# Conv1 of an attention and convolution chain: one product over 97 rows, or two over the halves of the array

### What does this kernel compute?

```python
xn = (xe - bn_mean) * (bn_gamma * rsqrt(bn_var + BN_EPS)) + bn_beta
q, k, v = split(xn @ w_qkv + b_qkv, 3)            # q, k less their mean over channels
q2 = l2n(q*q / (sum(q*q, axis=2) + 1e-7), axis=2)
k2 = l2n(k*k / (sum(k*k, axis=2) + 1e-7), axis=1)
t2 = einsum('bnc,bcd->bnd', q2, einsum('bnc,bnd->bcd', k2, v)) / sqrt(N)
attn = (v + t2) @ w_ln + b_ln
y = leaky_relu(conv1x1(concat([attn, shortcut]), w1) + b1, 0.2)     # Conv1: 96 -> 96
y = leaky_relu(conv3x3(y, w2, 'SAME') + b2, 0.2)                    # Conv2
y = conv1x1(y, w3) + b3 + shortcut
# then L1 (relu, 3x3 depthwise, 1x1), L2 (routed experts, expand to 192,
# 3x3 depthwise, project to 48), L3 (as L1)
```

### What was edited?

`xq` holds q² alone, for even and odd tokens together (partitions 0 to 47 and 64 to 111), so there are four groups of transposes and copies instead of eight. Conv1 of an even and an odd row group is four products: q² with `w1_q` and x with `w1_x`, each on the lower and the upper row half, x being read from `xcm`. They go to four banks in turn instead of two. `q2` is a tile of its own; x is loaded into it for the turn that makes `xcm`, and a second time into `tok` for the sums. The gather, `gt`, `gm`, `rk` and the weights are made for both halves; `mixed` moves into `dwa`, `gt` and `gm` into `xq`; the order of the expansions and of the loads changes with it.

```diff
-Q_AT, X_AT, ONE_AT, K_AT, TOK = 0, C, 2 * C, 2 * C + 1, 3 * C + 1
+X_AT, ONE_AT, K_AT, TOK = 0, C, C + 1, 2 * C + 1
-X_LOADS, XT_LOADS, STORES = STEP, 2 * STEP, 2 * STEP
+X_LOADS, XT_LOADS, STORES = 2 * STEP, 2 * STEP, 2 * STEP
-        w1_cur = sb("w1_cur", [C2 + 1, C2])
+        w1_q, w1_x = sb("w1_q", [P2, C2]), sb("w1_x", [P2 + 1, C2])
-        xq = sb("xq", [C2 + 1, 2, BANK])
+        q2 = sb("q2", [128, RUN, P2])
+        xq = sb("xq", [P2, 2, BANK])
+        gt, gm = xq[0:SUMS, 0, 0:P2], xq[0:SUMS, 0, 128:128 + P2]
+        mixed = dwa_flat[:, 2 * RUN * C:2 * RUN * C + 2 * C]
-        ring_c = Ring(banks[4:6], [(y1_max, CHUNKS, n + 1) for n in range(CHUNKS)]
+        ring_c = Ring(banks[4:6], [(y1_max, CHUNKS, n + 1) for n in (4, 5)]
+        def conv1_bank(k):
+            return banks[4 + 2 * (k // 2 % 2) + k % 2]
-        expand_beside = {7: (), 8: (9, 10, 11), **{k: (k + 2,) for k in range(7)}}
+        expand_beside = ((2,), (3, 4), (5, 6), (7, 8), (9, 10, 11))
...
         def load_x(sp, image):
             src = x_rows(image)
+            for par in range(2):
+                for j in range(STEP):
+                    dst = columns(tok[j * W:(j + 1) * W, :, :, :], par * TOK + X_AT, [[2 * TOK, RUN], [1, C]])
+                    sp.dma_start(dst, src[par, j]).then_inc(x_loaded, 16)
+        def load_xt(sp, image):
+            src = x_rows(image)
             wait(sp, conv2_done, CHUNKS * image)
-            for at, of, landed in ((TOK + X_AT - ODD_AT, 0, xt_loaded), (TOK + X_AT, 1, xt_loaded), (X_AT, 0, x_loaded)):
...
+                    dst = q2[j * W:(j + 1) * W, :, par * ODD_AT:par * ODD_AT + C]
+                    sp.dma_start(dst, src[par, j]).then_inc(xt_loaded, 16)
...
             def iteration(f, attn, back):
                 beside_l1(sp, f, (0, 1))
                 if attn is not None:
+                    load_xt(sp, attn)
+                beside_l1(sp, f, (2, 3))
+                if attn is not None:
                     load_x(sp, attn)
-                beside_l1(sp, f, (2, 3))
...
-                nc.tensor.matmul(ring_a.bank(A_G)[0:SUMS, 128:128 + C], gs[:, :], twin[:, :], start=True, stop=True).then_inc(gt_done, 1)
+                nc.tensor.matmul(ring_a.bank(A_G)[0:SUMS, 128:128 + P2], gs[:, :], twin[:, :], start=True, stop=True).then_inc(gt_done, 1)
...
             def conv1(image, f):
+                for j in range(PCHUNKS + 1):
+                    units = expand_beside[j] if f is not None else ()
+                    if j < PCHUNKS:
+                        if j == 0:
+                            pe.wait_ge(q_scaled, image + 1)
+                        bank = ring_a.take(pe, image, A_XQ + j)
+                        for m in range(4):
+                            last = nc.tensor.transpose(bank[0:P2, m * 128:(m + 1) * 128], q2[:, 4 * j + m, :], ident[:, :])
+                        last.then_inc(xqt_done, 1)
+                    for n in units[:1]:
+                        expand(f, n)
+                    if j > 0:
+                        conv1_pair(image, f, j - 1)
+                    for n in units[1:]:
+                        expand(f, n)
+            def conv1_pair(image, f, j):
+                if j == 0:
+                    pe.wait_ge(w1_ready, image + 1)
+                    for par in range(2):
+                        ring_c.take(pe, image, C_1 + par)
+                    if f is not None:
+                        after(pe, outc_ready, PCHUNKS * f)
+                elif j == 1:
+                    if f is not None:
+                        after(pe, ot_ready, 4 * f)
+                else:
+                    pe.wait_ge(y1_max, CHUNKS * image + 2 * (j - 1))
+                pe.wait_ge(xq_ready, PCHUNKS * image + j + 1)
+                pixels = slice(j * BANK, (j + 1) * BANK)
+                for par, at in enumerate((0, ODD_AT)):
+                    nc.tensor.matmul(conv1_bank(2 * j + par)[0:C2, :], w1_q[at:at + C, :], xq[at:at + C, j % 2, :],
+                                     start=True, stop=False)
+                for par, at in enumerate((0, ODD_AT)):
+                    nc.tensor.matmul(conv1_bank(2 * j + par)[0:C2, :], w1_x[at:at + C + 1, :], xcm[at:at + C + 1, pixels],
+                                     start=False, stop=True).then_inc(conv1_done, 1)
...
             def conv1_slope(image, f):
+                for j in range(PCHUNKS + 1):
+                    units = expand_beside[j] if f is not None else ()
+                    if j < PCHUNKS:
+                        act.wait_ge(xqt_done, PCHUNKS * image + j + 1)
+                        if j >= 2:
+                            act.wait_ge(conv1_done, CHUNKS * image + 2 * (j - 1))
+                        nc.scalar.activation(xq[:, j % 2, :], ring_a.bank(A_XQ + j)[0:P2, :], ACT.Copy).then_inc(xq_ready, 1)
+                    elif f is not None:
...
                         first_tap(f, 0)
+                    for n in units[:1]:
+                        if n >= 4:
+                            h1a_rows(f, n)
+                    for k in (2 * j - 1, 2 * j) if j > 0 else ():
                         act.wait_ge(conv1_done, CHUNKS * image + k)
...
-                        nc.scalar.activation(y1[:, (k - 1) % Y1_BUFFERS, :], ring_c.bank(C_1 + k - 1)[0:C2, :], ACT.Copy, scale=SLOPE)\
+                        nc.scalar.activation(y1[:, (k - 1) % Y1_BUFFERS, :], conv1_bank(k - 1)[0:C2, :], ACT.Copy, scale=SLOPE)\
                             .then_inc(y1_slope, 1)
-                    for n in expand_beside[k][k == CHUNKS:] if f is not None else ():
+                    for n in units[1:]:
                         if n >= 4:
                             h1a_rows(f, n)
```

More of the change, by code:

```diff
@@ L278, in conv_chain_kernel @@
                       + [(gt_ready, 2, 2), (w1_ready, 1, 1)]
-                      + [(xq_ready, CHUNKS, n + 1) for n in range(CHUNKS)])
+                      + [(xq_ready, PCHUNKS, n + 1) for n in range(PCHUNKS)])
         B_W3, B_L1, B_RW, B_HALO, B_E = 0, (4, 5, 6, 7), 8, 9, 10
@@ L371, in dyn_of, with mixed_of @@
             return dyn_last if image is LAST else dyn[:, :]
+        def mixed_of(image):
+            return tok_flat[:, 1280:1280 + 2 * C] if image is LAST else mixed
         def outc_of(image):
@@ L451, in y1_view, with tokens, queries, by_token @@
             return tile[:, r0:r0 + 2 * ROWS - 1:2, 1:W + 1]
-        def tokens(at, outer=()):
-            return columns(tok[:, :, :, :], at, [*outer, [TOK, 2 * RUN], [1, C]])
+        def tokens(at):
+            return columns(tok[:, :, :, :], at, [[2 * TOK, RUN], [TOK, 2], [1, C]])
+        def queries():
+            return columns(q2[:, :, :], 0, [[P2, RUN], [ODD_AT, 2], [1, C]])
+        def by_token(tile, at):
+            return tile[:, at, :].rearrange("p (i b) -> p i b", b=2)
+        def each_channel(tile, at):
+            return columns(tile[:, at, :], 0, [[2, RUN], [1, 2], [0, C]])
         def token(par, i, at, n):
@@ L520, in _ @@
             for at in (0, ODD_AT):
-                step(nc.vector.tensor_copy(twin[at:at + C, :], ident[at:at + C, at:at + C]))
+                for to in (0, ODD_AT):
+                    step(nc.vector.tensor_copy(twin[at:at + C, to:to + C], ident[at:at + C, at:at + C]))
             dve.wait_ge(prep_pe, 3)
@@ L535, in _ @@
             step(nc.vector.tensor_copy(wva_aug[:, :], banks[5][0:SUMS, 0:C2]))
-            step(nc.vector.tensor_copy(w1_cur[:, :], banks[6][0:C2 + 1, 0:C2]))
+            for at in (0, ODD_AT):
+                step(nc.vector.tensor_copy(w1_x[at:at + C + 1, :], banks[6][at:at + C + 1, 0:C2]))
             step(nc.vector.tensor_scalar(b2s[:, :], b2c[:, :], SLOPE, None, ALU.mult), "attention")
@@ L637, in scale_k @@
                 k = tokens(K_AT)
-                nc.vector.tensor_tensor(k, k, columns(u[:, :, :], 2 * RUN, [[1, 2 * RUN], [0, C]]), ALU.mult).then_inc(k_scaled, 1)
+                nc.vector.tensor_tensor(k, k, each_channel(u, 1), ALU.mult).then_inc(k_scaled, 1)
             def squares_of_q():
-                attn_chain(nc.vector.tensor_reduce(s1[:, 0, :], tokens(Q_AT), axis=AX.X, op=ALU.add))
+                attn_chain(nc.vector.tensor_reduce(by_token(s1, 0), queries(), axis=AX.X, op=ALU.add))
             def factors_of_q():
@@ L664, in norms_end @@
                 attn2_chain(nc.vector.tensor_tensor(r[:, 0, :], r[:, 0, :], u[:, 0, :], ALU.mult))
-                q = tokens(Q_AT)
-                nc.vector.tensor_tensor(q, q, columns(r[:, :, :], 0, [[1, 2 * RUN], [0, C]]), ALU.mult).then_inc(q_scaled, 1)
+                q = queries()
+                nc.vector.tensor_tensor(q, q, each_channel(r, 0), ALU.mult).then_inc(q_scaled, 1)
                 attn2_chain.end()
@@ L761, in conv1_out @@
                 for k in range(CHUNKS + 1):
-                    for n in expand_beside[k] if f is not None else ():
-                        if n < 4:
-                            h1b_rows(f, n)
```

(62 more changed lines are left out.)

51 lines of the change are left out of this document (24 added, 27 removed).

### Where does the old version spend its time?

One profiled execution on the slowest core, in us unless ns is written; L12 is line 12 of the kernel. 1 busy time (PEld: TensorE's weight loads), 2 busy tenths in 40 slices (PEclk: granted clock), 3 DMA queues, 4 the chain that ended last, 5 costly groups with the idle time before them and its releaser, 6 DMA issues.

```text
span 1019.5 us, 15287 instructions
## 1 busy us (share of the span) xinstructions
PE 961.8 (94%) x4854; PEld 611.8 (60%) x4854; DVE 861.8 (85%) x1229; ACT 483.4 (47%) x827; POOL 78.2 (8%) x112
## 2 busy tenths in 40 slices
PE   4799989999999999999999999999999999997987
PEld 4455756566665675666665675666666576554624
DVE  5773689997899969998799969999699978997980
ACT  3311554264724655365724655355733746344532
POOL 0210021000300012000300002000300003000000
PEclk8799989999999999999999999999999999998999
DMA  5243733385517654186516655177425665145315
GB/s 79 49 125 73 132 83 98 61 141 124 137 47 120 129 126 122 33 134 155 131 48 106 134 122 140 27 126 163 114 72 91 131 130 139 38 93 127 63 34 104
DMA packets 129520, 104.49 MB, mean 102 GB/s; under 512 B 97903, under 2 KB 98772, under 8 KB 129492
## 3 DMA queue, kind: packets, MB, share of 16 engines
q1 hardware_dynamic: 122196, 102.76, 48.4%
q10 hardware_dynamic: 7296, 1.38, 1.0%
HBM read 10.82 MB, written 6.29 MB: 17 GB/s over the span
## 4 chain that ended last, share of the span: by engine, by line
PE 69%; DVE 15%; ACT 5%; SPq 5%; issue 4%; DMA 2%; ACTq 1%; DVEq 0%
PE bank L1329 27%; PE bank L1365 7%; PE bank L1309 5%; PE bank L1335 5%; DVE dwa L717 4%; PE bank L1433 3%; SPq L1031 3%; PE bank L1380 3%; PE bank L1349 3%; PE bank L1381 3%; PE bank L1299 2%; DVE dwa L733 2%; DMA y_parts<-a_parts 2%; PE bank L1368 2%; PE bank L1367 2%
## 5 line engine op out<-in xcount | busy, mean ns | idle before, releaser
L717 DVE SCALAR_TENSOR_TENSOR dwa<-h1a,dyn,dwa 128x1024 f32<-128x1024 f32 x224 | 279.9, 1274 | 3.7 <-ACT dwa L1615 3.0
L1329 PE MATMUL bank<-y_parts,w_l 128*96 128x512 f32 x576 | 149.6, 404 | 0.6 <-issue 0.3
L1329 PE MATMUL bank<-y_parts,w_h 128*96 128x512 f32 x576 | 147.6, 400 | 0.0
L717 DVE SCALAR_TENSOR_TENSOR dwb<-h1b,dyn,dwb 128x1024 f32<-128x1024 f32 x112 | 142.8, 1275 | 0.0
L1177 POOL TENSOR_TENSOR y_low<-y,y_parts 96x512 fp32r<-96x512 f32 x56 | 73.7, 1316 | 774.9 <-DVE y L771 774.9
L1329 PEld LDWEIGHTS bank<-y_parts,w_l 128*96 128x96 f32 x576 | 90.8, 162 | 61.5 <-issue 22.4
L1365 PE MATMUL bank<-a_parts,wt_h 128*112 128x512 f32 x384 | 116.3, 410 | 6.8 <-DMA y_parts<-a_parts 6.0
L1329 PEld LDWEIGHTS bank<-y_parts,w_h 128*96 128x96 f32 x576 | 92.9, 161 | 44.3
L1365 PEld LDWEIGHTS bank<-a_parts,wt_h 128*112 128x112 f32 x384 | 62.7, 174 | 42.8 <-issue 21.1
L1309 PE MATMUL bank<-xq,w_cur 97*96 97x512 f32 x128 | 67.9, 611 | 3.5 <-DVE y L771 3.5
L1650 ACT ACTIVATE y<-bank,b2s 96x512 f32<-96x512 f32 x32 | 21.9, 683 | 102.6 <-PE bank L1335 102.6
(11 more groups left out here) (265 smaller groups left out, 1621.9 us busy)
## 6 DMA issues: line engine op xcount, KB each, us to landing
y_parts<-y_parts SPq DMA_DIRECT2D x32, 396.0 KB, 3.5
y_parts<-a_parts SPq DMA_DIRECT2D x64, 198.0 KB, 3.0
y_parts<-a_parts SPq DMA_DIRECT2D x64, 197.6 KB, 3.5
y_parts<-y_low SPq DMA_DIRECT2D x64, 132.0 KB, 3.3
a_parts<-a_parts SPq DMA_DIRECT2D x128, 66.0 KB, 2.4
tok<-in_x_dram SPq DMA_DIRECT2D x42, 192.0 KB, 5.0
x_even<-y_parts SPq DMA_DIRECT2D x32, 198.0 KB, 3.6
x_odd<-y_parts SPq DMA_DIRECT2D x32, 198.0 KB, 4.0
```

What stands on the lines that cost most here:

```text
L717: nc.vector.scalar_tensor_tensor(out=dst, in0=tap_input(n, t), scalar=weight, in1=dst, op0=ALU.mult, op1=ALU.add).then_inc(tap_step, 1)
L1329: nc.tensor.matmul(bank[0:C2, :], wgt[:, t, :], y1_parts[:, part, rows, cols], start=part + t == 0, stop=False)
```

### How long did it take before?

| | |
|---|---|
| median of 3 executions | 1022.58 us (1021.05 to 1022.93) |
| the profiled execution: its own time, its span | 1021.38 us, 1019.5 us |
| TensorE, VectorE, ScalarE, GpSimd busy | 961.8, 861.8, 483.4, 78.2 us |
| share of TensorE in the chain that ended last | 69% |
| Conv1 products, L1309, matmul records, busy, mean | 128, 67.9 us, 611 ns |
| copies into xq, L1590, number, busy, mean | 64, 37.4 us, 585 ns |
| slopes of Conv1, L1603, number, busy, mean | 64, 37.9 us, 592 ns |
| DMA share by slices | 0.1 to 0.8, 104.49 MB in all |

### Did it help?

Slower: a run takes 0.55% more time than it did.

| | before | after |
|---|---|---|
| median (lowest to highest), executions | 1022.88 us (1020.88 to 1025.79), 20 | 1028.47 us (1020.48 to 1033.52), 20 |
| the profiled execution: its own time, its span | 1021.38, 1019.5 us | 1028.4, 1026.5 us |
| TensorE, VectorE, ScalarE, GpSimd busy | 961.8, 861.8, 483.4, 78.2 us | 962.8, 860.0, 463.6, 77.6 us |
| data moved | 104.49 MB | 107.64 MB |

The ratio is 1.0055, with a 95% interval from 1.0038 to 1.0071: slower by 5.6 us.

A forecast was written before the change was run, and what follows sets the result against it. TensorE was taken to bound the loop, with VectorE close behind. TensorE's possible 2.5 us per image was limited by VectorE to about 1.6 to 2; 8 images x 2 = 16 us gave 1006 us, between 997 and 1015.

The forecast's parts named there:

- should hide: Loads and attention gather: the second x load and the wider gather (112 columns for 48) were to add no time.
- Transposes: 1.8 us less per image: TensorE's chain: 16 of 32 transposes go per image; four of them hold it 0.44 us, so 1.8 us less.
- nothing is added: Conv1's products: eight passes on row halves overlap, so a pair takes what two row groups took, at 0.86 us each.
- the slower outcome that the forecast feared: Conv1: row halves do not overlap, a pair takes 3.4 us instead of 1.7, about 1063 us; slower given 0.12.
- TensorE could gain about 2.5 us.: TensorE per image: fewer transposes, nothing added in Conv1, and shorter waits at the stage's end, about 2.5 us together.
- VectorE gains as much as its first tap comes sooner, about 1.6 to 2 us.: After Conv1: VectorE, full behind TensorE, limits the gain to its first tap's earlier start, about 1.6 to 2 us per image.
- Times eight.: Whole kernel: the gain of 2 us per image was counted for all 8 images, 16 us.

### Why was the prediction wrong?

The forecast was 1006 us, 16 us faster; the change made the kernel 5.6 us slower (ratio 1.0055, interval 1.0038 to 1.0071). The main cause of the loss is the start-up, which the forecast did not count: from the first instruction to the first product of the first image's expansion (64 columns of its halo, called the first halo product here; each iteration has one) it took 141.12 us instead of 132.57, a loss of 8.55. The steady loop, to which the forecast gave 2 us per image, gained 0.25 per turn. So the start-up turned the sign, and the loop's missing gain is the larger part of the 22.5 us between forecast and measured time.

**The second load of x "should hide": this failed ahead of the loop.** Inside the loop none of TensorE's waits names it. For image 0 its four transfers are issued by ScalarE ahead of its first square root, in a run of eight instead of six. The first four took 3.22 us to issue, the next four 6.49, and TensorE's first product that needs the root came 3.9 us late (14.35 us instead of 10.47). Conv1 began 6.0 us late. Of the other 2.1 us, 0.9 stand ahead of the score products (22.22 instead of 17.45 us), where parameter and weight products are made for both halves; the rest was not taken apart. With the second load issued behind the parameter work alone, the same four took 3.03 us, TensorE's first product behind the root came at 10.75 us, and the median fell to 1026.05 us. The Trainium skill (DMA: Bandwidth & Descriptors, Rules for kernel authors) says that spreading transfers over issuing engines brings no bandwidth and saves only the sequencer's issue time. The trace agrees on the second half: issue time, 6.49 us of it, was the cost; on bandwidth no run here tells.

**TensorE's clock in image 0's Conv1 was not foreseen.** In the new kernel's profiled execution three of its four pairs ran at a granted clock of 0.50, at 3.7 us each instead of 1.9, though TensorE was busy for 10.00 of 10 us from 50 to 60 us; before, that stretch had 1.00. From Conv1's first product to the first halo product that execution took 94.8 us. Five other executions of the new kernel or of variants of it, in which the clock rose in the first or second pair, took 91.1 to 92.0, so the low clock is worth about 3 us of the 8.55 there. In two of these five nothing ahead of that point was changed. So it is a matter of the single execution, and how often it happens isn't known. With seven unused products ahead of Conv1 it rose in the first pair, but that they were the reason is not shown.

**How sure the size of the loss at the start is.** Two executions of the kernel before reach the first halo product at 131.16 and 132.57 us, three of the new start at 136.45, 140.14 and 141.12: it is later in each, by 3.9 to 10 us. With the late load and the seven products together it came at 132.56 us, and the kernel took 1023.34 us (ratio 1.0001, interval 0.9975 to 1.0026). That shows that edits at the start alone can take the whole loss out of the median. The load alone returned 2.4 us of the median, the products alone 1.1, both 5.1, and this is not divided cleanly between them. Nor is the start the only place where the time can be had: with four of VectorE's 48 depthwise taps of each image but the last cut to one row, and the start left as it was, the median was 1023.40 us, also 5.1 lower.

**Transposes: 1.8 us less per image.** Right: four transposes hold TensorE 0.44 us, and four groups of four are gone.

**Row halves run side by side, "nothing is added".** Nearly right: eight passes hold the path for 1.89 us, where a row of eight would take 3.4, so the slower outcome that the forecast feared, 1063 us with halves that do not overlap, did not happen. But two unsplit groups took 1.72; the 0.17 per pair is 0.7 us per image, given back out of 1.8. The Trainium skill (TensorE: Matmul & The Clock Gate, Why this matters for your kernels) says that products of small depth placed in distinct row groups run concurrently; the trace agrees, by these 1.89 us.

**"TensorE could gain about 2.5 us."** It gained 1.43 up to Conv2's start: its busy time in that stage fell by 0.85 us (19.79 to 18.94), its idle time by 0.58 (0.70 to 0.12).

**"VectorE gains as much as its first tap comes sooner, about 1.6 to 2 us."** This is the step of the loop's sum that failed. The limit was named rightly, its term was not. The tap did not come sooner: counted from the iteration's halo product it came at 22.97 us, against 22.63. ScalarE's first slope came 2.0 us later in the iteration (7.72 against 5.72): 1.1 of that because the first pair starts behind one more expansion, 0.9 because Conv1's results arrive in pairs, each of which closes both banks only at its end. VectorE's first maximum so came 1.0 us later, and VectorE idled for 7.0 us in Conv1's stage instead of 6.0. Whether the old order of the expansions would have kept the tap early was not run. Behind Conv1, VectorE is busy for 74.50 of 74.64 us. TensorE reached Conv2 1.43 us sooner and gave 1.29 of it back there: 0.45 us at Conv2's third group and 0.89 instead of 0.43 ahead of the last projection are the waits that show. With eight of VectorE's 48 taps an image cut to one row, that stage fell back to 73.44 us and the loop to 114.66 a turn, so VectorE did hold it. With four cut, the loop gained 0.46 us; the same four cut in the kernel before gained 0.14, which is within what one loop differs from execution to execution. That the loop's last transfers set the pace is refuted for this part, as they were the same.

**Times eight.** Even the right gain per turn would have counted in the loop alone: the first Conv1 has no expansion beside it, and the loss arose ahead of it and in it.

What stays open: the time from the last-but-one to the last image's halo product takes 100.2 to 105.9 us in the profiled executions, the longer the lower the granted clock in it (1.00 and 0.94 at the two ends). This hides much of what a single edit returns at the start. And why TensorE, busy without a pause, stayed at the lower clock through this one Conv1 isn't shown.

### What carries over to other kernels?

Work taken off an engine moves the time only if the engine that the next stage waits for also gets its input sooner: look when the first result of a merged group closes, and how long the next engine idles for it, and not only how long the merged group takes. Count the stretch ahead of the loop by itself, as there may be no other work that hides an added issue. A load that is needed late should be issued behind the short work that the first products wait for.

### What did the runs show of the hardware?

- The time to issue the same transfers differs by a factor of two. Four of 192 KB took ScalarE 3.22 us as the first four, 6.49 us right behind them (5.25 and 6.88 in two other executions), and 3.03 us when issued at 16.04 us. Whether the four ahead on the queue or the other transfers of the start-up make the difference was not separated.
- Two halves of the array's rows (48 in each, 49 for x) work at once on different banks: eight passes of 512 columns in 1.89 us, 10% above the 1.72 us of four passes of 97 rows.
- A TensorE without idle time may stand at the lower clock for a long time: busy 10.00 of 10.00 us at a granted clock of 0.50, where the unsplit products of the kernel before ran at 1.00 in the same place. In two other executions of the same start the clock rose in Conv1's second pair: such a stretch isn't a property of the kernel.
- The gap ahead of the last image took 100.2 us at a mean granted clock of 1.00, 100.9 at 0.98, 104.4 at 0.95 and 105.9 at 0.94.
